# FFN's first partial sums added across partition halves on VectorE in place of a folding matmul; the activation's low part formed inside the normalisation chain

### Which function is being tuned?

```python
def _L0_gnn_ref(x, edge_index, W, b):
    ...
    norm = dinv[src] * dinv[dst]
    h = x @ W
    msg = h[src] * norm[:, None]
    out = jax.ops.segment_sum(msg, dst, num_segments=n) + b
    return jax.nn.relu(out)

def _L0_ffn_ref(x, U1, V1, b1, U2, V2, b2):
    P = jnp.einsum('bsd,dr->bsr', x, U1)                    # D = 1024, RANK = 256
    H = jax.nn.gelu(jnp.einsum('bsr,rf->bsf', P, V1) + b1)  # FF = 64
    Q = jnp.einsum('bsf,fr->bsr', H, U2)
    return jnp.einsum('bsr,rd->bsd', Q, V2) + b2

x = x + _L0_gnn_ref(_layernorm(x), edge_index, L0_gnn_W, L0_gnn_b)
x = x + _L0_ffn_ref(_layernorm(x)[None], ...)[0]
```

### Which lines change?

The 128x128 copy of the left half of the sums becomes a 64x256 copy of the lower partitions; VectorE adds the upper partitions' rows to it (64x256), and then, after a semaphore, the left to the right columns (64x128). TensorE's fold (a float32 matmul with a matrix of two unit diagonals, which added rows 0 to 63 to rows 64 to 127 and doubled them) is gone from the step; the matrix is still used once, in the setup. GELU, the high part and the low part work on 64 rows, and the low part is taken up by VectorE inside `coefs`, behind `ln_v`, where it stood behind `coefs` before.

```diff
-        h_sum = sb("h_sum", [P, P], F32)
-        h_t = sb("h_t", [P, P], F32)
+        h_two = sb("h_two", [P, 2 * P], F32)
+        h_lo, h_half = h_two[0:FF, :], h_two[FF:P, :]
+        fold = h_two[:, 0:P]
+        h_one_t = sb("h_one_t", [P, P], F32)
+        h_t, h_sum = h_one_t[0:FF, :], h_one_t[FF:P, :]
...
                 t = number(m, j)
                 act.wait_ge(h_ps, t + 1)
-                wait(act, h_folded, t)
-                act.copy(h_sum[:, :], ps_q[:, 0:P]).then_inc(h_parts, 1)
+                wait(act, h_summed, t)
+                act.copy(h_lo[:, :], ps_q[FF:P, 0:2 * P]).then_inc(h_parts, 1)
 
             def hidden(m, j):
                 t = number(m, j)
-                act.wait_ge(h_folded, t + 1)
+                act.wait_ge(h_summed, t + 1)
                 wait(act, h_ready, t * 2)
-                act.activation(h_t[:, :], ps_q[:, H2:H2 + P], ACT.Gelu_apprx_tanh, bias=b1_t[:, :],
+                act.activation(h_t[:, :], h_sum[:, :], ACT.Gelu_apprx_tanh, bias=b1_t[FF:P, :],
                                scale=1.0).then_inc(h_gelu, 1)
 
             def hidden_high(m, j):
                 t = number(m, j)
                 act.wait_ge(h_gelu, t + 1)
                 wait(act, q_ps, t)
-                act.copy(h_a[:, :], h_t[:, :]).then_inc(h_hi, 1)
-                act.copy(h_b[0:FF, :], h_t[0:FF, :]).then_inc(h_ready, 1)
+                act.copy(h_a[0:FF, :], h_t[:, :]).then_inc(h_hi, 1)
+                act.copy(h_b[0:FF, :], h_t[:, :]).then_inc(h_ready, 1)
...
                 link(dve.tensor_scalar(ln_v[:, cols], ln_mv[:, cols, 1], EPS, None, ALU.add))
+                if exists(*tile(m, j, -2)):
+                    hidden_low(*tile(m, j, -2))
                 inverse_root(ln_v[:, cols], ln_a[:, cols], ln_y[:, cols], link)
...
                 dve.wait_ge(h_parts, t + 1)
-                dve.tensor_tensor(h_sum[:, :], ps_q[:, P:2 * P], h_sum[:, :], ALU.add).then_inc(h_summed, 1)
+                wait(dve, h_gelu, t)
+                dve.tensor_tensor(h_half[:, :], ps_q[0:FF, 0:2 * P], h_lo[:, :], ALU.add).then_inc(h_halves, 1)
+                dve.wait_ge(h_halves, t + 1)
+                dve.tensor_tensor(h_sum[:, :], h_half[:, 0:P], h_half[:, P:2 * P], ALU.add).then_inc(h_summed, 1)
 
             def hidden_low(m, j):
                 t = number(m, j)
                 dve.wait_ge(h_hi, t + 1)
-                dve.tensor_tensor(h_a[FF:P, :], h_t[FF:P, :], h_a[FF:P, :].bitcast(F32),
+                dve.tensor_tensor(h_a[FF:P, :], h_t[:, :], h_a[0:FF, :].bitcast(F32),
                                   ALU.subtract).then_inc(h_ready, 1)
...
                         hidden_sum(*tile(m, j, -2))
-                    for shift, what in ((-2, hidden_low), (2, neighbour_rows), (1, low_part), (-2, result), (0, add_bias)):
+                        hidden_low(*tile(m, j, -2))
+                    for shift, what in ((2, neighbour_rows), (1, low_part), (-2, result), (0, add_bias)):
...
-            def ffn_fold(m, j):
-
-                t = number(m, j)
-                pe.wait_ge(h_summed, t + 1)
-                pe.matmul(ps_q[:, H2:H2 + P], fold[:, :], h_sum[:, :], start=True, stop=True).then_inc(h_folded, 1)
-
...
                     if exists(*now):
-                        product(*now, CUTS[0], CUTS[1])
-                    if exists(*past):
-                        ffn_fold(*past)
-                    if exists(*now):
-                        product(*now, CUTS[1], CUTS[2])
+                        product(*now, CUTS[0], CUTS[2])
```

More of the change, by code:

```diff
@@ L126, in gcn_ffn @@
         ident = sb("ident", [P, P], F32)
-        fold = sb("fold", [P, P], F32)
         below = sb("below", [P, P], F32)
@@ L211, in gcn_ffn @@
         fold_ready = sem("fold_ready")
-        xT_lo, h_parts, h_summed, h_folded = sem("xT_lo"), sem("h_parts"), sem("h_summed"), sem("h_folded")
+        xT_lo, h_parts, h_halves, h_summed = sem("xT_lo"), sem("h_parts"), sem("h_halves"), sem("h_summed")
         g_zero, g_rest_zero = sem("g_zero"), sem("g_rest_zero")
```

### What did one profiled run look like?

The page is one execution under the profiler, slowest core; times in us unless marked ns, Lnnn a source line. Parts: engine busy times, 40 slices in busy tenths (PEclk is TensorE's granted clock), DMA queues, the critical chain, the costliest instruction groups (busy, mean ns, idle before and its releaser), DMA issues. The chain is left out here.

```text
span 1307.1 us, 21601 instructions
## 1 busy us (share of the span) xinstructions
PE 1248.8 (96%) x6530; PEld 1056.5 (81%) x6530; DVE 1062.4 (81%) x2784; ACT 704.6 (54%) x888; POOL 772.4 (59%) x589
## 2 busy tenths in 40 slices
PE   4489999999999999999999999999999999999995
PEld 3368888888888888888888888888888888888883
DVE  8777888888888888888888888888888888888852
ACT  2336555555555555555555555555555555555542
POOL 6546666665666666556666665666666556666532
PEclk9689999999999999999999999999999999999996
DMA  6212222222222222222222222222222222222100
GB/s 233 76 43 68 95 76 80 83 97 83 80 97 82 81 79 95 88 80 81 96 78 82 90 97 80 82 90 84 79 81 98 90 83 81 98 80 82 52 33 34
DMA packets 39958, 109.96 MB, mean 84 GB/s; under 512 B 12428, under 2 KB 13516, under 8 KB 39926
## 3 DMA queue, kind: packets, MB, share of 16 engines
q1 hardware_dynamic: 26022, 89.03, 18.8%
q0 software_dynamic: 13904, 20.55, 5.3%
HBM read 89.48 MB, written 41.00 MB: 100 GB/s over the span
## 5 line engine op out<-in xcount | busy, mean ns | idle before, releaser
L1037 PE MATMUL ps_z<-w_lo,yt_hi 128*128 128x512 f32 x1264 | 508.3, 402 | 0.0
L1037 PE MATMUL ps_z<-w_hi,yt_hi 128*128 128x512 f32 x1264 | 504.6, 399 | 0.8 <-DVE yt_lo L852 0.7
L1037 PE MATMUL ps_z<-w_hi,yt_lo 128*128 128x512 f32 x1264 | 496.0, 392 | 0.0
L409 POOL TENSOR_TENSOR gn_r<-shared,in_tile 128x1024 fp32r<-128x1024 f32 x79 | 189.1, 2394 | 354.0 <-issue 273.9
L1037 PEld LDWEIGHTS ps_z<-w_hi,yt_hi 128*128 128x128 f32 x1264 | 238.0, 188 | 53.6 <-DVE yt_lo L852 1.5
L1037 PEld LDWEIGHTS ps_z<-w_hi,yt_lo 128*128 128x128 f32 x1264 | 238.8, 189 | 46.8
L1037 PEld LDWEIGHTS ps_z<-w_lo,yt_hi 128*128 128x128 f32 x1264 | 239.1, 189 | 39.8
L416 POOL TENSOR_TENSOR xt_r<-shared,xt_r 128x1024 fp32r<-128x1024 f32 x79 | 190.1, 2407 | 111.7 <-ACT shared L566 111.7
L831 DVE TENSOR_TENSOR shared<-ps_z,shared 128x512 f32<-128x512 f32 x158 | 109.3, 692 | 130.1 <-PE ps_z L1037 130.1
L424 POOL TENSOR_TENSOR shared<-shared 128x1024 f32<-128x1024 f32 x79 | 189.2, 2394 | 5.4 <-ACT shared L551 5.4
L557 ACT ACTIVATE shared<-shared,f_bi,f_sc 128x1024 f32<-128x1024 f32 x79 | 98.3, 1245 | 117.3 <-DVE f_bi L792 117.3
(11 more groups left out here) (177 smaller groups left out, 1781.7 us busy)
## 6 DMA issues: line engine op xcount, KB each, us to landing
shared<-in_x SPq DMA_DIRECT2D x78, 512.0 KB, 3.3
out<-shared SPq DMA_DIRECT2D x78, 512.0 KB, 2.6
shared<-in_L_gnn_W SPq DMA_DIRECT2D x8, 512.0 KB, 6.8
shared<-in_x,idx_src POOLq DMA_INDIRECT x79, 4.3
g_dinv<-dinv_dram,idx_dinv POOLq DMA_INDIRECT x79, 3.2
shared<-in_L_ffn_U SPq DMA_DIRECT2D x1, 1024.0 KB, 7.1
shared<-in_L_ffn_V SPq DMA_DIRECT2D x1, 1024.0 KB, 10.6
shared<-in_L_gnn_b SPq DMA_DIRECT2D x1, 512.0 KB, 4.2
```

Of the source, the lines that this page charges most:

```text
L409: pool.tensor_tensor(gn_r[:, :], gn_t, gn_hi_t.bitcast(F32), ALU.subtract).then_inc(gn_lo, 1)
L1037: mm = pe.matmul(ps_z[:, h * H2:(h + 1) * H2], y_part, w_part, start=(k == 0 and part == 0), stop=last)
```

### What were the times without the change?

| | |
|---|---|
| median of 3 runs | 1310.92 us (1309.28 to 1310.95) |
| the profiled execution | 1308.98 us, its span 1307.1 us |
| busy, share of the span | PE 96%, PEld 81%, DVE 81%, POOL 59%, ACT 54% |
| one step (from one start of the x1 transposes to the next, 649.90 to 665.23) | 15.33 us |
| ACT L573, copy of 128x128 from ps_q | 265 ns |
| ACT L546, cast of 128x1024 from ps_t | 1015 ns |
| ACT L579, GELU of 128x128 | 367 ns |
| DVE L814, add of 128x128, one operand in ps_q | 292 ns |
| DVE L819, subtraction of 64x128 in SBUF | 289 ns |
| DVE L831, add of 128x512, one operand in ps_z | 692 ns |

### Faster or slower?

Run time stayed within half a per cent, up by 0.3%.

The changed kernel takes 1313.11 us (median of 8 runs, 1312.55 to 1314.40), the kernel before in the same comparison 1309.17 us (8 runs): a ratio of 1.003, 95% interval 1.0019 to 1.0041, so slower by about 4 us. The profiled execution has a span of 1311.5 us against 1307.1 us.

The account below looks back on a forecast made before the run. TensorE was taken to bound the kernel, with VectorE's loop 0.24 us behind and taking over: 15.33 - 0.24 + 0.32 = 15.41 us a step, about +6 us less a little for overlap, so 1315 us, range 1302 to 1324 us.

Parts of the forecast that it names:

- The bound: Steady loop: TensorE sets the 15.33 us step before; with the change it waits for VectorE's loop, which nearly held it already.
- What the fold was worth: On TensorE: the fold costs 0.23 us a step, about 18 us over 79 tiles, if nothing else holds TensorE.
- The slack: Between the end of yt_lo and the x1 transposes' first weight load: VectorE has only 0.24 us to spare.
- The added work: Before the statistics of x1: wider copy, wider first add and dependent second add lengthen the loop by 0.26 to 0.36 us.
- The low part's place: On VectorE: moving hidden_low into the normalisation chain gives back what it costs, about 0.2 to 0.3 us each way.
- TensorE's own part: In the loop, up to FFN's first product: TensorE reaches it at the same distance as before.
- The sum: Step of the changed kernel: 15.33 - 0.24 + 0.32 = 15.41 us, +0.08 us a step, about +6 us in all.
- The way to a faster kernel: Second add overlaps statistics, hidden_low fills a chain gap: loop +0.14 us, step 15.23 us, about 1303 us; chance of faster 0.30.

### Why was the prediction right, with several of its terms off?

**The bound.** The prediction said that TensorE sets the step before and that VectorE's loop (transposes of x1, FFN's first product, the copy, the adds, statistics, chain, `yt_lo`, transposes) comes close behind and takes over. That is what happened. In the changed kernel the transposes start 0.15 us behind the end of `yt_lo`, where they stood 0.52 us behind it before, and TensorE waits 0.24 us a step in the mean. A matmul of the fold's shape, its result unused, put back into the changed kernel cost 0.9 us in all (1314.03 against 1313.11 us): TensorE had time to give away. The page's busy share of TensorE, 95% after and 96% before, does not show this. The Trainium skill, "Perfetto Trace Analysis", section "Identifying the Most-Contended Engine", says that the matmul busy share is no good measure of how close a kernel is to roofline, because matmuls are pipelined. The trace shows the overlap: products are recorded with 0.39 us and start 0.23 us apart, so that of a wait of 0.24 us (653.04 to 653.28) only the last 0.08 us appear as idle.

**The main cause of the slowdown.** VectorE's two dependent adds stand in that loop, the fold did not. The way from the end of FFN's first product to the statistics of x1 took 0.85 us before and takes 1.27 us now. In the mean of 65 steps it grew by 0.41 us, which is all that the loop had to spare, so nothing came back for the fold. With the second add alone left out, the changed kernel took 1293.55 us, 19.6 us less, and its mean step fell from 15.36 to 15.11 us.

**What the fold was worth.** It was put at 0.23 us a step or 18 us. With the fold left out of the kernel before and nothing put in its place, it took 1288.64 us: 20.5 us less, 0.25 us a step. So the change had 20 us to win, and the loop took all of it and 4 us more.

**The slack.** What VectorE's loop had to spare was mis-sized: 0.24 us said, 0.37 us measured (0.52 - 0.15 us between the end of `yt_lo` and the first matmul of the transposes), and 0.41 us in the mean of 65 steps (0.51 - 0.10 us). The prediction counted from `yt_lo`'s end to the weight load at 665.00. That load started early, together with the product ahead of it, and its matmul started at 665.23, 0.23 us later, as products do. In the changed kernel, where TensorE waits, `yt_lo` ends at 668.53, the load starts at 668.65 and its matmul at 668.68; in about half of the other steps the matmul starts 0.05 us behind `yt_lo`. The room of a waiting engine is better read at the matmul than at the load.

**The added work.** What the copy and the two adds put on the loop was mis-sized too: 0.26 to 0.36 us said, 0.42 us measured. The copy (0.37 us) and the first add (0.42 us) came out as said. The second add took 0.34 us in the step that was measured (0.31 us in the mean), for 0.29 us, and nothing overlapped: the statistics start 0.03 us behind its end, while elsewhere on VectorE a next instruction starts 0.09 us ahead of the end of the one before (the normalised neighbour rows `gn` from 666.59 for 0.81 us, `yt_lo` at 667.31). The Trainium skill, "VectorE: DVE Perf Modes", section "Two Vector instructions with no wait between them", says that an instruction is held until every earlier one has finished where its output starts in another group of 32 partitions than the last output into that memory, or an input in another group than the last instruction's first input from it. The trace agrees: the second add reads and writes partitions 64 to 127, the statistics start from partition 0, and they come 0.03 us behind the end; the 0.09 us ahead are seen between two instructions that both start from partition 0.

**The low part's place.** Forming the activation's low part inside the normalisation chain instead of behind it was called neutral for VectorE. It is not: with the low part put back behind the chain the changed kernel took 1318.93 us, 5.8 us more. Behind the chain it stretches the way from the chain's last small operation (`x_bi`) to the normalised neighbour rows (`gn`): 0.57 us from start to start with it (667.38 to 667.95), 0.13 us without it (666.46 to 666.59), so 0.44 us. In the chain it costs 0.31 us (663.94 to 664.25 in the changed kernel). From the statistics of x1 to the start of `yt_lo` VectorE needs 5.82 us with the low part behind the chain and 5.70 us with it inside, which agrees with that difference of 0.13 us. The mean step differs by 0.06 us only (15.42 against 15.36 us). In the mean of 65 steps VectorE's way is 0.11 us longer with the low part behind the chain and TensorE's part of the loop 0.04 us shorter: the aggregation's matmul then starts 0.36 us behind its input `gn_r`, which GpSimd makes from `gn`, instead of 0.18 us, and the next product follows it after 0.46 us instead of 0.50 us.

**TensorE's own part.** It was put at no change. From the start of the transposes to ScalarE's copy it took 7.06 us in the mean before and takes 7.18 us now. From the start of the transposes to the next product it takes 0.83 us instead of 0.79 us. The aggregation's matmul starts only 0.18 us behind its input `gn_r`, which GpSimd makes from VectorE's `gn` (0.71 us before), and the next product follows it after 0.50 us instead of 0.45 us. The rest was not followed up.

**The sum.** 15.33 - 0.24 + 0.32 = 15.41 us was said. In the mean of 65 steps 15.32 - 0.41 + 0.41 + 0.12 - 0.04 = 15.40 us is measured: the slack, the copy and the adds, TensorE's part, and the rest of VectorE's. The slack was 0.17 us too small, the added work 0.09 us too small, and 0.08 us stood in no term. These errors cancelled, so the mechanism was foreseen, and that 1315 us came so close was luck. The way to a faster kernel asked for a loop that grows by 0.14 us; the second add would have had to cost almost nothing.

### What carries over to other kernels?

Before work is moved off the bounding engine, find the loop on which the receiving engine sits, and its slack at the point where the two meet: here 20 us of TensorE's time were traded for 0.42 us a step on a loop that had 0.37 to 0.41 us to spare. An operation outside the loop that sets the step is cheap to keep: a matmul of the fold's shape cost 0.9 us in the changed kernel, and 20.5 us where TensorE set the step. An operation inside it counts by its place too: one dependent add of 0.3 us was worth 19.6 us, and the activation's low part, only moved, 5.8 us. Read the slack at the start of the work that waits, not at a prefetch that runs ahead of it.

### What did the runs show of the hardware beyond that?

A three-column VectorE operation in SBUF (`ln_v`, the variances plus a constant) is stretched when it meets the last part of a DMA issue on GpSimd. In the kernel before it took 173 ns in the mean; in the changed kernel, where it comes 0.7 us behind the start of GpSimd's issue, 253 ns:

```profile
662.93 1.00 POOL L400 DMA_INDIRECT g_dinv<-dinv_dram,idx_dinv  x1 [0.30 <-issue]
...
663.63 0.28 DVE L790 TENSOR_SCALAR ln_v<-ln_mv 128x3 f32<-128x3 f32 x1
```

It ends at 663.91, just ahead of the issue's end at 663.93, as a stretched one did in the kernel with the second add left out (0.41 us, 623.15 and 623.18). In the changed kernel 55 of the 74 such operations near this issue start 0.55 to 0.72 us behind its start, take 0.25 to 0.42 us and end 0.02 to 0.04 us ahead of its end. The 17 that start later than that take 0.17 to 0.18 us. In the kernel before 73 of 74 start at most 0.32 us behind it and take 0.17 us; the one that starts 0.55 us behind takes 0.41 us. In the changed kernel this takes 0.08 us of VectorE's loop in the mean step, and it hid what the low part's new place gave: VectorE's way from the statistics of x1 to the end of `yt_lo` is 6.94 us before and 6.92 us after, with 0.11 us more in `ln_v` (0.28 against 0.17 us) and 0.13 us less around the low part. The Trainium skill, "SBUF — State Buffer", section "SBUF: two separate sides", has GpSimd and some kinds of VectorE instruction share a pair of ports, which the instruction that starts first holds to its end while the other is blocked. By that rule GpSimd could be holding them here while it writes the DMA's descriptors. No run here shows it: the coincidence in time is seen, and that the port is the reason was not tried.
